# Other row shares for the cores: the keys-only unit falls away, the first tile becomes a smaller unit, all others take two blocks

**Profiler page.** How to read it: one execution, slowest core, us unless ns; L and a number is a source line. 1 busy time by engine, 2 the same in 40 slices (tenths; PEclk the granted TensorE clock), 3 DMA queues, 4 the chain that set the end, 5 groups by cost and what they waited for, 6 DMA issues and landing times.

```text
span 434.7 us, 9357 instructions; the slowest of 8 cores (428.1 to 434.7 us)
## 1 busy us (share of the span) xinstructions
PE 343.7 (79%) x3529; PEld 241.6 (56%) x3529; DVE 301.7 (69%) x790; ACT 229.4 (53%) x443; POOL 200.3 (46%) x226
## 2 busy tenths in 40 slices
PE   3977996983889988767888888878787878787674
PEld 3864763942556766424656556564556455554473
DVE  1456697568496966396979797958887797868502
ACT  1345413432456565535675766656476747664522
POOL 3463043536263736263737374653747374636200
PEclk9999887785588888868999999989999999998965
DMA  8859970001101050101010601052102410110100
GB/s 202 203 127 256 277 246 14 2 1 37 38 0 50 2 195 2 34 0 50 2 50 2 209 22 50 2 153 100 48 3 72 180 49 2 52 24 7 44 2 9
DMA packets 19479, 30.60 MB, mean 70 GB/s; under 512 B 6624, under 2 KB 13931, under 8 KB 18667
## 3 DMA queue, kind: packets, MB, share of 16 engines
q1 hardware_dynamic: 19347, 29.97, 24.3%
q10 hardware_dynamic: 88, 0.04, 0.0%
HBM read 22.04 MB, written 0.10 MB: 51 GB/s over the span
## 4 chain that ended last, share of the span: by engine, by line
PE 27%; POOL 25%; issue 25%; DVE 18%; ACT 2%; DMA 1%; POOLq 0%; SPq 0%; DVEq 0%; ACTq 0%
POOL heads L1689 12%; POOL heads L1697 5%; POOL probs L1703 5%; PE bank L1215 4%; PE bank L1285 2%; PE bank L433 2%; PE bank L1196 2%; PE bank L1300 2%; DVE xn_all L683 2%; PE bank L1292 2%; POOL lnr L1720 2%; DVE row_top L1555 1%; DVE probs L1561 1%; PE bank L381 1%; DMA s_wk<-in_L_xattn_W_K 1%
## 5 line engine op out<-in xcount | busy, mean ns | idle before, releaser
L1689 POOL TENSOR_TENSOR heads<-kept,turned 128x512 f32<-128x512 f32 x54 | 68.0, 1269 | 14.5 <-DVE turned L1504 14.5
L1697 POOL TENSOR_TENSOR heads<-heads,factor 128x512 f32<-128x512 f32 x41 | 48.7, 1202 | 53.1 <-DVE factor L1540 53.1
L1703 POOL TENSOR_TENSOR probs<-probs,rowinv 128x512 f32<-128x512 f32 x22 | 22.5, 1042 | 85.1 <-DVE rowinv L1568 85.1
L1175 PE MATMUL bank<-wqkv,xs 128*128 128x512 f32 x108 | 57.5, 659 | 1.8 <-ACT xs L1391 1.7
L1196 PE MATMUL bank<-ident,heads 128*128 128x128 f32 x216 | 36.3, 309 | 18.2 <-POOL heads L1697 18.1
L1196 PEld LDWEIGHTS bank<-ident,heads 128*128 128x128 f32 x216 | 27.8, 160 | 25.0 <-POOL heads L1697 24.9
L1498 DVE TENSOR_TENSOR kept<-bank,cos_l 128x512 f32<-128x512 f32 x54 | 37.0, 685 | 3.3 <-ACT squares L1396 3.3
L1555 DVE TENSOR_REDUCE row_top<-bank 128x8 f32<-128x512 f32 x22 | 15.2, 692 | 31.8 <-PE bank L1215 31.3
L1380 ACT COPY qT<-bank 64x512 f32<-64x512 f32 x52 | 30.1, 580 | 12.9 <-PE bank L1196 12.6
L1504 DVE TENSOR_TENSOR turned<-bank,sin_l 128x512 f32<-128x512 f32 x54 | 36.8, 681 | 0.0
L1512 DVE TENSOR_REDUCE factor<-squares 128x8 f32<-128x512 f32 x54 | 36.3, 675 | 0.0
(11 more groups left out here) (207 smaller groups left out, 762.0 us busy)
## 6 DMA issues: line engine op xcount, KB each, us to landing
wqkv<-in_L_ffn_Wqkv SPq DMA_DIRECT2D x6, 1536.0 KB, 9.3
v_win<-v_raw SPq DMA_DIRECT2D x21, 256.0 KB, 3.2
v_win<-v_raw SPq DMA_DIRECT2D x18, 128.0 KB, 3.1
w<-in_L_ffn_W SPq DMA_DIRECT2D x6, 341.0 KB, 8.5
w_ew<-in_L_ffn_ew SPq DMA_DIRECT2D x2, 512.0 KB, 5.5
w<-in_L_ffn_W SPq DMA_DIRECT2D x2, 384.0 KB
s_wk<-in_L_xattn_W_K SPq DMA_DIRECT2D x1, 512.0 KB, 5.8
s_wq<-in_L_xattn_W_Q SPq DMA_DIRECT2D x1, 512.0 KB, 7.5
```

Of the source, the lines that this page charges most:

```text
L1175: pe.matmul(PIECE[p][:], xs[:, 0:P], wqkv[:, layer % 2, first:first + 512], start=True, stop=True).then_inc(qk_out, 1)
L1689: pool.tensor_tensor(heads[:, p, :], kept[:, p, :], turned[:, p, :], ALU.add).then_inc(joined, 1)
L1697: pool.tensor_tensor(h, h, r, ALU.mult).then_inc(normed, 1)
L1703: pool.tensor_tensor(p, p, r, ALU.mult).then_inc(probs_done, 1)
```

**Timings so far.**

| | before |
|---|---|
| median of 3 runs | 437.24 us (436.73 to 442.06) |
| profiled execution, its own time | 436.5 us |
| span of its slowest core (core 3) | 434.7 us |
| spans of the 8 cores | 428.1 to 434.7 us |
| mean granted TensorE clock of the cores | 0.874 to 0.929 |
| busy: PE, DVE, ACT, POOL | 343.7, 301.7, 229.4, 200.3 us |
| chain that ended last, by engine | PE 27%, POOL 25%, issue 25%, DVE 18% |

**Reference program.**

```python
def shift_tokens(t):
    a, s = jnp.split(t, 2, -1)
    s = jnp.pad(s, ((0, 0), (1, 0), (0, 0)))[:, :-1]
    return jnp.concatenate([a, s], -1)
...
def attn_layer(x, Wqkv, qs, ksc, Wo):
    ...
    q = l2norm(q) * qs
    k = l2norm(k) * ksc
    ...
    q = q * cos * scale + rotate_half(q) * sin * scale
    inv = 1.0 / scale
    k = k * cos * inv + rotate_half(k) * sin * inv
    out = local_attention(q, k, v)
    out = out.transpose(0, 2, 1, 3).reshape(b, n, INNER)
    return out @ Wo

def ffn_layer(x, g, bln, W1, b1, W2, b2):
    mu = x.mean(-1, keepdims=True)
    var = ((x - mu) ** 2).mean(-1, keepdims=True)
    xn = (x - mu) / jnp.sqrt(var + 1e-05) * g + bln
    hg = xn @ W1 + b1
    a, gate = jnp.split(hg, 2, -1)
    return a * jax.nn.gelu(gate, approximate=False) @ W2 + b2
for i in range(DEPTH):
    x = attn_layer(shift_tokens(x), Wqkv[i], q_scale[i], k_scale[i], Wo[i]) + x
    x = ffn_layer(shift_tokens(x), ln_g[i], ln_b[i], W1[i], b1[i], W2[i], b2[i]) + x
return x
```

**Modification.** The cores give 256, 86, 85 and 85 rows. Tile 0 of layer 0 becomes a "middle" unit: it has two pieces (keys), values and one attention group, without feed-forward. The queries of its last 32 rows are computed into rows 0 to 31 of the key pieces, whose keys the kernel doesn't use: a second matmul writes them there, the rotary tables of those rows are those of the queries, and two further copies move them to the query buffer. Only the second window of the group is scored and attended. The other twelve units are tiles 1 and 2 of each layer, all whole and with two blocks; the unit of layer 1 that had keys only is gone. The two rotary tables are loaded in six transfers instead of two. In layers 1 to 5 the first row of tile 1 no longer takes over the row before it. The rest of the diff renames conditions (`keys` to `unit`, `both_blocks` to `whole`) and counts attention by unit.

```diff
-GIVEN = [192, 107, 107, 106]
+GIVEN = [256, 86, 85, 85]
...
-KEYS_ONLY, WHOLE = 0, 1
+MIDDLE, WHOLE = 0, 1
 
 
 def local_units():
 
-    units = []
+    own = [WINDOW - max(GIVEN[1:]) - REACH * (LAYERS - 1 - layer) for layer in range(LAYERS)]
+    assert own[0] == P == WINDOW - GIVEN[0], "the first tile gives one row to the second, and keys"
+    units = [(0, 0, MIDDLE)]
     for layer in range(LAYERS):
-        own = WINDOW - max(GIVEN[1:]) - REACH * (LAYERS - 1 - layer)
-        attended = min(own - 1, WINDOW - GIVEN[0])
-        for t in range(TILES):
-            if (t + 1) * P > attended:
-                units.append((layer, t, WHOLE, int(t * P + HALF <= attended)))
-            elif (t + 1) * P > own - 1 - WIN:
-                units.append((layer, t, KEYS_ONLY, None))
+        assert own[layer] >= P + REACH * layer
+        units += [(layer, t, WHOLE) for t in range(1, TILES)]
     return units
...
-BLOCKS_OF = lambda u: () if u[2] != WHOLE else (1,) if u[3] else (0, 1)
-GROUPS_OF = lambda u: len(BLOCKS_OF(u))
+GROUPS_OF = lambda u: 2 if u[2] == WHOLE else 1
 GROUPS = counted(GROUPS_OF)
-PLACES = counted(lambda u: 3 * (u[2] == WHOLE))
+PLACES_OF = lambda u: 3 if u[2] == WHOLE else 1
+PLACES = counted(PLACES_OF)
...
-        (lw.cos_t[:], w["cos"]), (lw.sin_t[:], w["sin"]), (lw.valid[:], w["valid"]),
+        (lw.cos_t[:, 1:TILES], w["cos"][:, 1:TILES]), (lw.sin_t[:, 1:TILES], w["sin"][:, 1:TILES]),
+        (lw.cos_t[WIN:P, 0, 1], w["cos"][WIN:P, 0, 1]), (lw.cos_t[0:WIN, 0, 1], w["cos"][P - WIN:P, 0, 0]),
+        (lw.sin_t[WIN:P, 0, 1], w["sin"][WIN:P, 0, 1]), (lw.sin_t[0:WIN, 0, 1], w["sin"][P - WIN:P, 0, 0]),
+        (lw.valid[:], w["valid"]),
...
+    def opens_rows(n):
+
+        return whole(n) and UNITS[n][0] > 0 and UNITS[n][1] == 1
...
-            sp.dma_start(v_win[HALF:P, 0:1, :], cur[WIN:WIN + HALF]).then_inc(v_placed, 16)
-            if both_blocks(n):
+            if whole(n):
+                sp.dma_start(v_win[HALF:P, 0:1, :], cur[WIN:WIN + HALF]).then_inc(v_placed, 16)
                 sp.dma_start(v_win[WIN:HALF, 0:1, :], cur[0:WIN]).then_inc(v_placed, 16)
                 sp.dma_start(v_win[0:WIN, 0:1, :], prev[P - WIN:P]).then_inc(v_placed, 16)
             else:
-                sp.dma_start(v_win[0:HALF, 0:1, :], cur[WIN:WIN + HALF]).then_inc(v_placed, 16)
                 sp.dma_start(v_win[0:HALF, 1:2, :], cur[HALF:P]).then_inc(v_placed, 16)
 
-        for n, (layer, _, far, _) in enumerate(UNITS):
-            if far == WHOLE:
-                place_values(n)
+        for n, (layer, _, _) in enumerate(UNITS):
+            place_values(n)
...
-            pe.matmul(PIECE[p][:], xs[:, 0:P], wqkv[:, layer % 2, first:first + 512],
-                      start=True, stop=True).then_inc(qk_out, 1)
+            ins = pe.matmul(PIECE[p][:], xs[:, 0:P], wqkv[:, layer % 2, first:first + 512], start=True, stop=True)
+            if not whole(n):
+                ins = pe.matmul(PIECE[p][0:WIN, :], xs[:, P - WIN:P],
+                                wqkv[:, layer % 2, first - INNER:first - INNER + 512], start=True, stop=True)
+            ins.then_inc(qk_out, 1)
...
         def scores(i, g):
 
-            last = 2 * g + 2 if both_blocks(i) else 4
             pe.wait_ge(keys_kept, i + 1)
-            pe.wait_ge(head_copied, PIECES[i] + last)
-            need(pe, attn_copied, 2 * WHOLES[i] - 1 + g)
+            pe.wait_ge(head_copied, PIECES[i] + 2 * g + 2)
+            need(pe, attn_copied, 2 * i - 1 + g)
             sc, t = SC[g], UNITS[i][1]
-            if both_blocks(i):
+            if whole(i):
                 seen = band16[:, t].unsqueeze(1).broadcast_to([P, 4, 2, SEEN])
             else:
                 seen = band16[:, t, 1].unsqueeze(1).broadcast_to([P, 8, SEEN])
             pe.matmul(sc[:], ident16[:], seen, start=True, stop=False, skip_group_check=True)
             for u in range(8):
                 pair, block = column(i, g, u)
-                for half in range(2):
+                for half in windows(i):
...
         def project_out(i):
-            pe.wait_ge(attn_copied, 2 * WHOLES[i] + 2)
+            pe.wait_ge(attn_copied, 2 * i + 2)
             need(pe, x_done, WHOLES[i])
+            if i > 0 and not whole(i - 1):
+                pe.wait_ge(mid_done, i)
             for k in range(PAIRS):
                 ins = pe.matmul(MX[1][:, 0:D], aT[:, k, :], wo[:, UNITS[i][0], k, :],
                                 start=(k == 0), stop=(k == PAIRS - 1))
@@ -1260,16 +1262,15 @@
 
         def shift_mid(i):
 
-            a = WHOLES[i]
-            pe.wait_ge(mid_done, a + 1)
-            need(pe, hidden_done, FC * a)
+            pe.wait_ge(mid_done, i + 1)
+            need(pe, hidden_done, FC * WHOLES[i])
             if whole(i + 1):
                 pe.wait_ge(rotated, PIECES[i + 1] + 3)
             half = D // 2
-            pe.matmul(MX[0][:, 0:half], ident[:], mid[:, a % 2, 0:half], start=True, stop=True)
-            ins = pe.matmul(MX[0][:, half:D], shift[:, 0, :], mid[:, a % 2, half:D], start=True, stop=a == 0)
-            if a > 0:
-                ins = pe.matmul(MX[0][:, half:D], shift[:, 1, :], mid[:, 1 - a % 2, half:D], start=False, stop=True)
+            pe.matmul(MX[0][:, 0:half], ident[:], mid[:, i % 2, 0:half], start=True, stop=True)
+            ins = pe.matmul(MX[0][:, half:D], shift[:, 0, :], mid[:, i % 2, half:D], start=True, stop=opens_rows(i))
+            if not opens_rows(i):
+                ins = pe.matmul(MX[0][:, half:D], shift[:, 1, :], mid[:, 1 - i % 2, half:D], start=False, stop=True)
...
         def step(this, next):
-            if keys(next):
+            if unit(next):
                 project_qk(next, 0)
                 project_qk(next, 1)
             if whole(next):
                 project_qk(next, 2)
+            if unit(this):
+                transpose_probs(this, 0)
             if whole(this):
-                transpose_probs(this, 0)
-            if both_blocks(this):
                 transpose_probs(this, 1)
             if whole(next):
                 project_qk(next, 3)
+            if unit(this):
+                attend(this, 0)
             if whole(this):
-                attend(this, 0)
-            if both_blocks(this):
                 attend(this, 1)
...
+                for h in () if whole(n) else range(2):
+                    rows = slice(HD * h, HD * h + HD)
+                    src = TR[p % 2][rows, :].rearrange("p (k t) -> p k t", k=4)
+                    ins = act.copy(qT[rows, pairs, 3, WIN * h:WIN * h + WIN], src[:, :, 0:WIN])
...
-            act.copy(xs[late_rows, 0:1], xs[late_rows, P:P + 1]).then_inc(xs_step, 1)
+            act.activation(xs[late_rows, 0:1], xs[late_rows, P:P + 1], ACT.Copy, scale=0.0 if opens_rows(n) else 1.0)\
+                .then_inc(xs_step, 1)
...
-            if both_blocks(i):
-                dst, src = aT[:, :, HALF * o:HALF * o + HALF], SC[o][:]
+                need(act, attn_out, i)
+            if whole(i):
+                dst, src = aT[:, :, HALF * o:HALF * o + HALF], SC[o][:].rearrange("p (k t) -> p k t", t=HALF)
             else:
-                dst, src = aT[:, o::2, HALF:P], SC[o][:, 0:4 * HALF]
-            act.copy(dst, src.rearrange("p (k t) -> p k t", t=HALF)).then_inc(attn_copied, 1)
+                dst = aT[:, o::2, P - WIN:P]
+                src = SC[o][:, 0:4 * HALF].rearrange("p (k t) -> p k t", t=HALF)[:, :, WIN:HALF]
+            act.copy(dst, src).then_inc(attn_copied, 1)
...
-            pool.tensor_tensor(cos_l[:, n % 2], cos_t[:, t], qk_scale[:, layer], ALU.mult).then_inc(tables_done, 1)
-            pool.tensor_tensor(sin_l[:, n % 2], sin_t[:, t], qk_swapped[:, layer], ALU.mult).then_inc(tables_done, 1)
+            if whole(n):
+                pool.tensor_tensor(cos_l[:, n % 2], cos_t[:, t], qk_scale[:, layer], ALU.mult).then_inc(tables_done, 1)
+                pool.tensor_tensor(sin_l[:, n % 2], sin_t[:, t], qk_swapped[:, layer], ALU.mult).then_inc(tables_done, 1)
+                return
+            last = slice(0, WIN)
+            pool.tensor_tensor(cos_l[:, 0, 1], cos_t[:, t, 1], qk_scale[:, layer, 1], ALU.mult).then_inc(keys_tabled, 1)
+            pool.tensor_tensor(sin_l[:, 0, 1], sin_t[:, t, 1], qk_swapped[:, layer, 1], ALU.mult).then_inc(keys_tabled, 1)
+            pool.wait_ge(keys_tabled, 2)
+            pool.tensor_tensor(cos_l[last, 0, 1], cos_t[last, t, 1], qk_scale[last, layer, 0], ALU.mult)\
+                .then_inc(tables_done, 1)
+            pool.tensor_tensor(sin_l[last, 0, 1], sin_t[last, t, 1], qk_swapped[last, layer, 0], ALU.mult)\
+                .then_inc(tables_done, 1)
```

More of the change, by code:

```diff
@@ L964, in local_weights @@
     return lw
-N_SMALL = 16
+N_SMALL = 20
 def load_local_tables(sp, w, lw):
@@ L1086, in local_stage @@
     joined, probs_done = sem("joined"), sem("probs_done")
-    v_placed = sem("v_placed")
+    v_placed, keys_tabled = sem("v_placed"), sem("keys_tabled")
     ROOT = 8
```

(78 more changed lines are left out.)

**After the run.** The edit saved 5.3% of the run time.

| | before | after |
|---|---|---|
| median of four executions | 436.99 us | 415.62 us (413.95 to 417.32) |
| ratio | | 0.9471, 95% interval 0.9352 to 0.9591 |
| profiled execution, its own time | 436.5 us | 413.95 us |
| span of its slowest core (core 3 in both) | 434.7 us | 412.2 us |
| busy: PE, DVE, ACT, POOL | 343.7, 301.7, 229.4, 200.3 us | 338.9, 290.8, 223.1, 193.0 us |

The kernel is 21.4 us faster. That is more than any engine lost in busy time: PE 4.8 us, ACT 6.3, POOL 7.3 and DVE 10.9 us. The probabilities of the 13 units start at 111.80, 134.05, 158.09, 181.78, 205.49, 228.24, 251.02, 273.77, 296.58, 319.33, 342.08, 364.83 and 387.55 us (line 1718 now). This is the view of busy time by stretch of the kernel after, core 3; its rows answer to the earlier trace rows.

A forecast was written before the change was run, and what follows sets the result against it. No engine is full; the number and length of chained steps count. Savings of 17.4 + 7 + 0.5 less 1.5 and 1 give 22.4 us, so 414.8 us, stated as 414, 8 in 10 between 406 and 421.

The forecast's parts named there:

- second term: First unit, falling from four pieces to two: estimated 7 us saved, after the key piece's extra work gives some back.
- keys-only unit: Layer 1: its step and the following one took 41.02 us; without it one 23.67 us step is left, 17.4 us saved.
- first unit, from its input to its probabilities: First unit's 27.24 us: 8.17 us behind POOL's last normalisation, four rotations and two reductions counted; 7 us saved.
- step behind it, without a feed-forward: Step following the first unit: loses the feed-forward part, but the next unit's own chain remains; only 0.5 us saved.
- one more step at the lower clock: If full grant comes at the same moment, one further step runs at 23.67 instead of 22.75 us: 1 us lost.
- two blocks instead of one in layers 3 to 5: First units of three layers: a pair took 45.01 us against 45.5 us for two full steps; 1.5 us against the change.
- clock term: Steps after the removed unit: 1 us lost if full grant comes at the same moment, 7 us if never.

**Why the prediction was right in the sum and wrong in its second term.**

The change made the kernel 21.4 us faster (436.99 to 415.62 us, ratio 0.9471, 0.9352 to 0.9591); 414 us had been forecast, with 406 to 421 as the range. The main cause is the keys-only unit of layer 1, a unit that gave nothing but keys and values for its neighbour and yet took a step of its own. With it the probabilities of the unit before and of the unit behind it stood 41.02 us apart, without it 23.69 us. The kernel before with that unit alone taken out showed the same 23.69 us, so 17.3 of the 21.4 us are its work. That the sum came within 1.6 us is in part luck: two terms were off by 3.9 and 2.0 us in opposite directions, and 2.3 us come from ahead of the change.

Core 3 was the slowest in both profiled executions, so its two spans, 434.7 and 412.2 us, can be split term by term:

| term | forecast | measured on core 3 |
|---|---|---|
| keys-only unit | -17.4 us | -17.3 us (41.02 to 23.69) |
| first unit, from its input to its probabilities | -7 us | -3.1 us (26.29 to 23.23) |
| step behind it, without a feed-forward | -0.5 us | -0.4 us (22.66 to 22.25) |
| the step after that | none | +0.4 us (23.67 to 24.04) |
| one more step at the lower clock | +1 us | +1.0 us (22.73 to 23.71) |
| two blocks instead of one in layers 3 to 5 | +1.5 us | -0.5 us (137.00 to 136.53 for six steps) |
| front stages, up to the first unit's input | none | -2.3 us (90.91 to 88.57) |
| last stretch | none | -0.3 us (24.94 to 24.65) |
| sum | -22.4 us | -22.5 us |

**Right in the main: the number of steps counts.** The forecast said that no engine is full where the change acts. At a clock of 1.00 that holds: in a full step of 22.75 us PE, the busiest, worked 19.28 us. At 0.81 it holds less well, and the unit that was dropped stood there on the slowest core: before, PE was busy 22.04 of 23.67 us. The price of the step doesn't rest on it. The keys-only unit cost most of a turn of the chain (transpose, projection, rotation, square roots, normalisation, copy), 17.3 us, while PE lost 9.3 us of work in that stretch (31.12 to 21.87 us) and DVE 7.2 us. Cores at 1.00 on both sides of it show the same and more. This is core 7 of the kernel with two blocks in layers 3 to 5, which still has that unit, in the stretch with it and in the one behind:

```profile
158.69:197.98 39.29, 28.04 (x291) 17.43 (x291) 25.88 (x64) 19.91 (x39) 18.13 (x20) 0.91 0.08 24
197.98:220.71 22.73, 19.30 (x273) 13.44 (x272) 19.05 (x49) 15.17 (x29) 12.70 (x14) 1.00 0.09 25
```

On the eight cores of that run the stretch took 39.3 to 42.0 us at mean grants of 0.91 to 0.84, where a core at 1.00 without the unit took 22.74 us: there it cost 16.6 to 19.2 us, the more the lower the clock fell inside it.

**Wrong: the first unit's gain.** The forecast gave it 7 us, because 8.17 us lay behind POOL's last normalisation "while pieces three and four are finished". That reading failed. What lies there is the head transposes, the scores and the softmax of the unit itself, and a unit that attends keeps them, with half of its value projection now among them: from the end of that normalisation to the start of the probabilities it was 9.0 us before and 9.6 us after. What went was the part ahead of it, the rotations, reductions and square roots of pieces three and four on DVE: from the input to the end of the last normalisation 108.17 - 90.91 = 17.3 us before and 102.23 - 88.57 = 13.7 us after. The value projection shows why the tail grew. Its second half filled a wait before, and now stands in the chain between the head transposes and the scores; first the kernel before, then the kernel after, core 3:

```profile
103.55 1.92 PE L1181 MATMUL bank<-wqkv,xs 128*128 128x512 f32 x2
...
106.62 1.55 POOL L1697 TENSOR_TENSOR heads<-heads,factor 128x512 f32<-128x512 f32 x1 [1.58 <-DVE factor L1540]
```

```profile
100.19 2.04 POOL L1712 TENSOR_TENSOR heads<-heads,factor 128x512 f32<-128x512 f32 x2 [1.78 <-DVE factor L1545]
...
103.19 1.91 PE L1182 MATMUL bank<-wqkv,xs 128*128 128x512 f32 x2
```

Net it is 3.1 us on cores granted a clock of 0.81 at that time; with the following two stretches, 2.9 to 3.2 us on such cores and 4.9 to 5.3 us on cores at 1.00, against a kernel that has the new list of units but the old first one.

**Part of the first unit's gain was given back by the extra matmuls.** They compute the last 32 queries into the free rows of the key pieces, and the squares of a piece wait for them. This timeline of the changed kernel, core 3, shows it (start us, us, engine line operation, and in brackets the idle time before and what ended it):

```profile
88.88 1.34 PE L1173 MATMUL bank<-wqkv,xs 128*128 128x512 f32 x2 [0.93 <-ACT xs L1397]
...
90.15 1.90 PE L1175 MATMUL bank<-wqkv,xs 128*32 128x512 f32 x2
...
91.98 1.96 PE L1173 MATMUL bank<-wqkv,xs 128*128 128x512 f32 x2
92.09 0.60 ACT L1402 ACTIVATE squares<-bank 128x512 f32<-128x512 f32 x1 [3.26 <-PE bank L1175]
...
93.87 1.24 PE L1175 MATMUL bank<-wqkv,xs 128*32 128x512 f32 x2
```

ACT waited 3.26 us until line 1175, the extra matmuls, was done. With them issued twice the kernel took 417.01 us where the changed kernel took 415.00 us on the same chip, and the first unit's stretch grew from 23.23 to 24.19 us; without them it was 20.08 us on a core with a grant of 0.75 inside the stretch, where the changed kernel showed 21.14 us at 0.76. So they cost about 1 us.

**Right in the steps, given back by the clock: the second block.** The forecast put 1.5 us against the change, because a pair of a one-block and a two-block unit took 21.88 + 23.13 = 45.0 us, where two full steps take 45.5 us. Read from steps at a clock of 1.00 that holds: three such pairs are 135.0 us, and with two blocks in all units the six steps took 136.5 us in the kernel after and 137.1 us where two blocks were the only edit. What the forecast didn't count is that the kernel with one-block units doesn't run at 1.00 all the way. On all sixteen profiled cores with them the clock fell during at least one of the six steps, and these took 137.0 us in the median; with two blocks, on 48 cores of six profiles, no such drop lengthened a step. So the measured net is -0.5 us on core 3, and with two blocks as the only edit the kernel took 434.34 us for 433.62 us (ratio 1.0013, 0.9967 to 1.0059). Why the clock fell beside the one-block units isn't shown.

**Right for the slowest core: the clock term.** The forecast let one more step run at the lower clock, 1 us. The step from 181.78 to 205.49 us ran at a granted clock of 0.83 and took 23.71 us, its like at 1.00 took 22.75 us. On the Trainium skill's page "TensorE: Matmul & The Clock Gate" (section "Seeing it yourself"), a peak-current limit is told of that takes a die to 13/16 of the clock once three of its cores run dense matmuls. The 0.81 of these rows agrees with the level, but the rows don't agree with a whole die: in the profiled execution of the kernel after, cores 2 and 3 were at 0.81, and cores 0 and 1 of the same die at 1.00, where the term is nothing.

**Not forecast: the front stages.** They are the same code in both kernels but for four more table transfers. The first unit's input was complete on the eight cores at 85.4 to 90.9 us before and at 85.9 to 89.9 us after, so the 2.3 us of core 3 are the spread between cores and not an effect that the traces show. Together with the second block, 2.0 us better than forecast, they filled the 3.9 us that the first unit fell short. The forecast counted neither the drops of the clock nor that spread.

**What to carry to other kernels.**

In a pipeline whose steps are chains and not full engines, count the steps: a small unit that takes a turn of its own costs most of a turn (17.3 us of 23.7 here), while more work inside a turn can cost little (a second block in three units: 5.4 us of PE work in six steps, 1.5 to 2.1 us in steps at full clock and nothing in the net). Read steps that are free of drops of the clock apart from those with one, and ask which of the two kernels has the drops. Before a gap is booked as removable, name the operations in it and ask which of them the smaller unit still has; a gap behind the last normalisation belongs to the transposes, the scores and the softmax, and work that filled a wait elsewhere can move into it. Compare stretches between cores of the same granted clock before a difference of a few microseconds is given a cause.

**What the runs showed of the hardware.**

A matmul that gives 32 rows costs what one of 128 rows costs: in the changed kernel's first unit the four of 128x512 with 32 weight columns (line 1175) took 0.70 to 1.06 us each, median 0.88, and the four with 128 columns (line 1173) 0.70 to 1.22 us, median 0.88. The free rows are free in the buffer and not in time. The Trainium skill's page "TensorE: Matmul & The Clock Gate" (section "Back-to-back issue gap") gives the isolated gap between matmuls by N, the moving columns, alone, and the rows agree.

In the six of the eight profiles that had cores granted 0.81, that grant ended between 202 and 209 us after the start, whichever kernel ran and whatever stood there; the other two (two blocks alone, and the changed kernel without the extra matmuls) had no core at 0.81. The view by stretch shows it, first the kernel before (core 3), in the middle of a unit behind the keys-only one:

```profile
196.00:203.00 7.00, 4.94 (x72) 3.79 (x69) 3.06 (x6) 3.02 (x7) 2.37 (x3) 0.81 0.27 77
203.00:227.00 24.00, 20.72 (x277) 14.01 (x275) 20.22 (x50) 15.81 (x30) 12.69 (x14) 1.00 0.08 24
```

then the kernel after (core 3), one unit further on:

```profile
200.00:203.00 3.00, 2.55 (x41) 1.88 (x40) 0.35 (x1) 2.51 (x7) 0.00 (x0) 0.81 0.01 3
204.00:207.00 3.00, 2.33 (x9) 0.99 (x7) 2.79 (x7) 2.50 (x5) 1.51 (x2) 1.00 0.00 0
```

The grant also ended there in kernels without the keys-only unit, so its quiet stage was not what brought the full clock back. Why some cores were at 1.00 all along stays open.

A short drop of the clock cost a step 1.3 us where units of one block stood. Before, core 3 and core 5 in the step to the first unit of layer 3:

```profile
272.76:297.19 24.43, 19.98 (x240) 13.86 (x239) 17.73 (x47) 15.39 (x30) 12.69 (x14) 0.93 0.36 112
...
288.00:292.00 4.00, 3.89 (x21) 3.56 (x19) 0.93 (x4) 2.62 (x6) 1.52 (x3) 0.57 0.88 213
```

```profile
270.53:293.64 23.11, 18.59 (x240) 12.38 (x239) 17.73 (x47) 15.29 (x30) 12.69 (x14) 1.00 0.37 108
```

Core 3 was granted 0.57 from 288 to 292 us, for most of it the level of 1.2 GHz, core 5 had 1.00 throughout that step, and their steps differ by 24.43 - 23.11 = 1.3 us. Core 5 had its drop later: of its six steps the one from 338.62 to 362.60 us took 23.98 us at a mean grant of 0.86, where its like took 21.88 us. In the kernel after, the six steps to the units of layers 3 to 5 show 1.00 over the whole 136.53 us.
